# Product-key loop: pair sums and one half's right weights on GpSimd, all low halves on VectorE, turn after the experts

### Which function is being tuned?

```python
# _L0_ffn_ref: product-key expert layer, called twice (before and after the recurrent block)
sim = jnp.einsum('pbnhd,hkpd->pbnhk', q, keys)      # 2 halves x 8 heads x 64 keys
s, i = jax.lax.top_k(sim, k)                        # k = 8
all_scores = (sx[..., :, None] + sy[..., None, :]).reshape(b, n, h, k * k)
all_idx = (ix[..., :, None] * nk + iy[..., None, :]).reshape(b, n, h, k * k)
scores, pk = jax.lax.top_k(all_scores, k)
idx = jnp.take_along_axis(all_idx, pk, axis=-1)
w_down = key_in[idx]; w_up = key_out[idx]           # 4096 experts
o = jnp.einsum('bnd,bnhkd->bnhk', inputs, w_down)
o = jax.nn.gelu(o, approximate=False) * jax.nn.softmax(scores, axis=-1)
return jnp.einsum('bnhk,bnhkd->bnd', o, w_up)
```

### What does the change do?

GpSimd makes the pair sums and both right weightings of half 1 (`right_low`, `right_high`), and its left operands are those of the third quarter instead of the last. VectorE makes all eight low halves; the negative-identity matmul and ScalarE's copy behind it are gone. `turn` stands after `experts` in g = 1 instead of ahead of `build`. The order of VectorE's search operations over the groups is new.

```diff
                 @block.gpsimd
+                    def sums(u):
+                        pool.wait_ge(top_ready, 2 * u + 2)
+                        wait_count(pool, ixy_ready, u)
+                        pool.tensor_tensor(pair, top[:, 0:H, :]..., top[:, H:2 * H, :]..., ALU.add).then_inc(pairs_ready, 1)
+                    def right_low(v, h):
+                        pool.wait_ge(eq_ready, 2 * v + h + 1)
+                        pool.tensor_tensor(cells(right[:, h, 1]), cells(right[:, h, 0]), row(v, 3, h * HM, HM), ALU.mult)
+                    def right_high(v, h):
+                        ...
-                    def last_lefts(v):
+                    def third_lefts(v):
                         pool.wait_ge(catT_ready, v + 1)
-                        wait_count(pool, built, NB * v)
+                        wait_count(pool, built, NB * (v - 1) + 3)
...
-                            if g == 7 and has(t + 2):
-                                last_lefts(t + 2)
+                            if g == 0 and has(t + 1):
+                                right_low(t + 1, 1)
+                                right_high(t + 1, 1)
+                            if g == 2 and has(t + 3):
+                                sums(t + 3)
+                            if g == 4 and has(t + 2):
+                                third_lefts(t + 2)
                 @block.tensor
-                    def subtract(t, g):
-                        pe.matmul(bank(t, g), neg_ident[:], GP[:, g % RING, 0, :], start=False, stop=True, ...)
...
-                            if g == 1 and has(t + 2):
-                                turn(t + 2)
                             if g % 2 == 1 and has(t + 1):
                                 build(t + 1, g // 2)
                             if has(t):
                                 experts(t, g)
+                            if g == 1 and has(t + 2):
+                                turn(t + 2)
...
-                            if has(t) and g - 1 in BY_TENSOR:
-                                subtract(t, g - 1)
                 @block.scalar
-                    def low(t, g):
-                        act.activation(GP[:, g % RING, 1, :], bank(t, g), ACT.Copy).then_inc(low_by_scalar, 1)
                 @block.vector     # order of the group loop, after product(t, g)
-   g=3 bests   g=4 excess picks   g=5 ranks left_hot(v,0)   g=6 choose   g=7 fold_in1 totals right_low(v,0) fold_in2 inverse
+   g=3 picks   g=4 ranks add_x hots   g=5 choose   g=6 right_low(v,0) fold_in1 fold_in2   g=7 right_high(v,0) totals
-                            if has(t) and g not in BY_TENSOR:
+                            if has(t):
                                 low(t, g)
-   then  g=0 left_hot(t+1,2) right_hot(t+1,1)   g=2 right_low(t+1,1) sums   g=3 right_high(t+1,1)   g=5 hots
-         g=6 right_hot(v,0) left_hot(v,1) fold_in0   g=7 halves weights right_high(v,0) indices low_weights
+   then  g=0 right_hot(t+1,1)   g=2 bests   g=3 excess   g=4 left_hot(t+1,3)   g=5 left_hot(v,0) right_hot(v,0) fold_in0
+         g=6 left_hot(v,1) halves   g=7 inverse indices weights low_weights row_stats(t-1)
```

More of the change, by code:

```diff
@@ L473, in peer_ffn @@
             GP = b.sb("GP", [P, RING, 2, JG * P], F16)
-            neg_ident = b.sb("neg_ident", [P, P], F16)
-            BY_TENSOR = (0, 6)
             BANKS = 3
@@ L490, in peer_ffn @@
             cat_ready, cat_turned, catT_ready = b.sem("cat_ready"), b.sem("cat_turned"), b.sem("catT_ready")
-            left_ready, last_left_ready, eq_ready, right_ready, built, A_ready = (
-                b.sem(n) for n in ("left_ready", "last_left_ready", "eq_ready", "right_ready", "built", "A_ready"))
+            left_ready, third_left_ready, eq_ready, right_ready, built, A_ready = (
+                b.sem(n) for n in ("left_ready", "third_left_ready", "eq_ready", "right_ready", "built", "A_ready"))
             o_done, gelu_done, prod_ready, high_ready, prod_used, x_added = (
                 b.sem(n) for n in ("o_done", "gelu_done", "prod_ready", "high_ready", "prod_used", "x_added"))
-            neg_ready, rest_ready, low_by_vector, low_by_scalar = (
-                b.sem(n) for n in ("neg_ready", "rest_ready", "low_by_vector", "low_by_scalar"))
+            low_ready = b.sem("low_ready")
             consts = b.sem("consts")
@@ L516, in bank @@
                 return psO[:, (NG * t + g) % BANKS, :]
[L518 to L526, removed]
             with nc.Block() as block:
@@ L533, in _, with cells, row @@
                               allow_small_or_imprecise_dtypes=True).then_inc(consts, 1)
+                    def cells(ap):
+                        return ap.rearrange("p m (c r) -> p m c r", r=RUN)
+                    def row(v, n, first, tokens, width=NJ):
+                        return (catT[:, v % 2, n, first:first + tokens, :].unsqueeze(2)
+                                .broadcast_to([P, tokens, width // RUN, RUN]))
+                    def sums(u):
+                        pool.wait_ge(top_ready, 2 * u + 2)
+                        wait_count(pool, ixy_ready, u)
+                        pool.tensor_tensor(pair, top[:, 0:H, :].unsqueeze(3).broadcast_to([P, H, K, K]),
+                                          top[:, H:2 * H, :].unsqueeze(2).broadcast_to([P, H, K, K]), ALU.add
+                                          ).then_inc(pairs_ready, 1)
+                    def right_low(v, h):
+                        pool.wait_ge(eq_ready, 2 * v + h + 1)
+                        pool.tensor_tensor(cells(right[:, h, 1]), cells(right[:, h, 0]), row(v, 3, h * HM, HM), ALU.mult)
+                    def right_high(v, h):
+                        pool.wait_ge(eq_ready, 2 * v + h + 1)
+                        pool.tensor_tensor(cells(right[:, h, 0]), cells(right[:, h, 0]), row(v, 2, h * HM, HM), ALU.mult
+                                          ).then_inc(right_ready, 1)
                     pool.wait_ge(consts, 1)
-                    def last_lefts(v):
+                    def third_lefts(v):
                         pool.wait_ge(catT_ready, v + 1)
-                        wait_count(pool, built, NB * v)
+                        wait_count(pool, built, NB * (v - 1) + 3)
                         for n in range(MQ):
-                            ins = pool.tensor_scalar(left[:, 1, HM - MQ + n, :], iota128[:], ixT[:, v % 2, n:n + 1],
+                            ins = pool.tensor_scalar(left[:, 1, n, :], iota128[:], ixT[:, v % 2, n:n + 1],
                                                      None, ALU.is_equal)
-                        ins.then_inc(last_left_ready, 1)
+                        ins.then_inc(third_left_ready, 1)
                     for t in steps:
@@ L591, in experts @@
                             pe.wait_ge(keys_there, 16 * len(KEYS))
-                        wait_low(pe, NG * t + g + 1 - BANKS)
+                        wait_count(pe, low_ready, NG * t + g + 1 - BANKS)
                         for j in range(JG):
@@ L601, in experts @@
                         mm.then_inc(o_done, 1)
-                    def subtract(t, g):
[L605 to L609, removed]
                     def combine(t, g):
-                        wait_low(pe, NG * t + g + 1)
+                        pe.wait_ge(low_ready, NG * t + g + 1)
                         if t == 0 and g == 0 and SPLIT_KEYS:
@@ L630, in build @@
                         h = q // (NB // 2)
-                        if q < NB - 1:
-                            pe.wait_ge(left_ready, (NB - 1) * v + q + 1)
+                        if q == 2:
+                            pe.wait_ge(third_left_ready, v + 1)
                         else:
-                            pe.wait_ge(last_left_ready, v + 1)
+                            pe.wait_ge(left_ready, (NB - 1) * v + min(q, 2) + 1)
                         pe.wait_ge(right_ready, 2 * v + h + 1)
@@ L710, in high @@
                         act.activation(GP[:, g % RING, 0, :], bank(t, g), ACT.Copy).then_inc(high_ready, 1)
-                    def low(t, g):
-                        act.wait_ge(rest_ready, tensor_lows(NG * t + g) + 1)
-                        act.activation(GP[:, g % RING, 1, :], bank(t, g), ACT.Copy).then_inc(low_by_scalar, 1)
                     def copy_cat(v, s):
@@ L723, in copy_cat @@
                             wait_count(act, right_ready, 2 * v - 2)
-                            wait_count(act, last_left_ready, v - 1)
-                        act.activation(ixT[rows, v % 2, :], src[:, 0, P // 2 - MQ:P // 2], ACT.Copy)
+                            wait_count(act, left_ready, (NB - 1) * (v - 1))
+                            wait_count(act, third_left_ready, v - 1)
+                        act.activation(ixT[rows, v % 2, :], src[:, 0, HM:HM + MQ], ACT.Copy)
                         ins = act.activation(catT[rows, v % 2, :, :, :],
@@ L766, in _ @@
                                 act.wait_ge(out_low, PIECES)
[L767 to L770, removed]
                             if has(t):
```

(52 more changed lines are left out.)

### Where does the old version spend its time?

How to read it: one execution, slowest core, us unless ns; L and a number is a source line. 1 busy time by engine, 2 the same in 40 slices (tenths; PEclk the granted TensorE clock), 3 DMA queues, 4 the chain that set the end, 5 groups by cost and what they waited for, 6 DMA issues and landing times. The chain is left out here.

```text
span 2558.2 us, 76322 instructions; the slowest of 8 cores (2544.1 to 2558.2 us)
## 1 busy us (share of the span) xinstructions
PE 2217.6 (87%) x31274; PEld 1617.3 (63%) x31274; DVE 2120.3 (83%) x6934; ACT 1512.1 (59%) x2502; POOL 834.9 (33%) x960
## 2 busy tenths in 40 slices
PE   4379999999999999858999864999999979669996
PEld 3168888888888888724656552888888944322223
DVE  7699999999999998559898758999999556669965
ACT  3567777777776776446666444677777520227771
POOL 2544444444444444212343323444445200010000
PEclk9589999999999999978999977999999989869997
DMA  8401000000000000010000042000000010121101
GB/s 223 125 38 73 7 9 7 7 7 7 7 9 7 7 7 3 19 41 1 1 1 1 1 116 101 7 7 7 7 7 5 3 34 1 36 73 41 40 15 48
DMA packets 63726, 73.73 MB, mean 29 GB/s; under 512 B 30928, under 2 KB 55568, under 8 KB 61968
## 3 DMA queue, kind: packets, MB, share of 16 engines
q1 hardware_dynamic: 63376, 68.84, 9.2%
HBM read 49.64 MB, written 19.19 MB: 27 GB/s over the span
## 5 line engine op out<-in xcount | busy, mean ns | idle before, releaser
L541 POOL TENSOR_SCALAR peer0b_left<-peer0b_iota,peer0b_ixT 128x128 f16<-128x128 f16 x512 | 414.5, 827 | 504.6 <-PE peer0b_psA L643 503.7
L598 PE MATMUL peer0b_psO<-peer_yTp,peer_keyin 128*128 128x128 f16 x6144 | 388.2, 220 | 0.0
L623 PE MATMUL peer0b_psX<-peer_keyout,peer0b_GP 128*128 128x256 f16 x3072 | 376.9, 273 | 0.0
L598 PEld LDWEIGHTS peer0b_psO<-peer_yTp,peer_keyin 128*128 128x128 f16 x6144 | 356.2, 98 | 26.0 <-issue 0.5
L623 PEld LDWEIGHTS peer0b_psX<-peer_keyout,peer0b_GP 128*128 128x128 f16 x3072 | 290.0, 98 | 29.1
L541 POOL TENSOR_SCALAR peer1b_left<-peer1b_iota,peer1b_ixT 128x128 f16<-128x128 f16 x256 | 206.5, 824 | 261.6 <-PE peer1b_psA L643 242.0
L704 ACT ACTIVATE peer0b_psO<-peer0b_psO 128x512 f32<-128x512 f32 x256 | 149.0, 582 | 176.4 <-PE peer0b_psO L598 173.1
L808 DVE TENSOR_TENSOR peer0b_psO<-peer0b_psO,peer0b_A 128x512 f32<-128x512 f32 x256 | 177.5, 693 | 60.6 <-ACT peer0b_psO L704 57.3
L710 ACT ACTIVATE peer0b_GP<-peer0b_psO 128x512 f16<-128x512 f32 x256 | 152.8, 597 | 90.6 <-DVE peer0b_psO L808 90.6
L598 PE MATMUL peer1b_psO<-peer_yTp,peer_keyin 128*128 128x128 f16 x3072 | 194.0, 220 | 0.0
L623 PE MATMUL peer1b_psX<-peer_keyout,peer1b_GP 128*128 128x256 f16 x1536 | 188.3, 273 | 0.0
(11 more groups left out here) (440 smaller groups left out, 4642.5 us busy)
## 6 DMA issues: line engine op xcount, KB each, us to landing
peer_yTp<-yT_scratch SPq DMA_DIRECT2D x48, 128.0 KB, 2.1
all_x<-in_x SPq DMA_DIRECT2D x4, 1024.0 KB, 14.3
peer0a_raw<-in_key_inT SPq DMA_DIRECT2D x16, 256.0 KB, 4.2
yT_scratch<-peer0a_yTh SPq DMA_DIRECT2D x16, 256.0 KB, 4.3
peer0b_raw_out<-in_key_out SPq DMA_DIRECT2D x16, 256.0 KB, 3.2
keys_scratch<-peer_keyin SPq DMA_DIRECT2D x2, 2048.0 KB, 7.7
keys_scratch<-peer_keyout SPq DMA_DIRECT2D x2, 2048.0 KB, 7.3
peer_keyin<-keys_scratch SPq DMA_DIRECT2D x2, 2048.0 KB, 14.5
```

Of the source, the lines that this page charges most:

```text
L541: ins = pool.tensor_scalar(left[:, 1, HM - MQ + n, :], iota128[:], ixT[:, v % 2, n:n + 1], None, ALU.is_equal)
L598: mm = pe.matmul(bank(t, g)[:, j * P:(j + 1) * P], keyin[:, kp, at:at + P], yTp[:, t % RT, yp, h, :], start=(j == 0 and h == 0 and n == 0) ...
L623: mm = pe.matmul(psX[:, t % 2, 0:D], GP[:, g % RING, gp, j * P:(j + 1) * P], keyout[:, kp, jj * D:(jj + 1) * D], start=(jj == 0 and n == 0 ...
```

### What were the times without the change?

| | |
|---|---|
| median of 3 runs | 2562.75 us |
| profiled execution, its own time | 2559.95 us |
| its span on the slowest core | 2558.2 us (cores: 2544.1 to 2558.2) |
| PE busy, whole span | 2217.6 us, 87% |
| DVE busy, whole span | 2120.3 us, 83% |
| ACT busy, whole span | 1512.1 us, 59% |
| POOL busy, whole span | 834.9 us, 33% |
| peer0 loop, final add of each tile | starts 194.6 to 1078.6 us |
| `turn` in 20 steps of peer0 | starts 416.0 to 976.1 us, 29.5 us a step |

### What was predicted before the run?

TensorE's path (28.25 us a step) and VectorE's load (27.5 us) were both taken as 97% full or more; 0.9 us gained in each of 48 steps, 43 us, gave likeliest 2520 us, range 2498 to 2560.

### Did it help?

Run time went down by 2.3%.

The changed kernel took 2502.95 us (median of 4 runs, 2500.13 to 2718.47), the kernel before 2582.94 us in its 4. One of the first four and two of the second were slowed on some cores, and every ratio and every time of a run from here on leaves such executions out. What is left is 2501.1 us against 2560.9 us: ratio 0.977, 95% interval 0.9742 to 0.9799, so 2.3% faster. The profiled execution took 2501.11 us.

A forecast was written before the change was run, and what follows sets the result against it.

The forecast's parts named there:

- The sum of TensorE's path: TensorE, product-key step: two subtractions of 0.22 us go and the turn's wait is hidden, about 1.25 us, leaving 28.25 us.
- the turn's wait: TensorE's 0.81 us wait per step for VectorE's last search result; putting the turn behind the experts should hide it.
- The discount: Small waits between gelu, product and low half stay, so 0.9 us instead of 1.25 in each of 48 steps: 43 us.
- The second loop: Second product-key loop before the change: VectorE read as the fuller engine, 91% against TensorE's 82%, at clock 0.89.
- VectorE's load: VectorE per step: two low halves come, two right weightings and the pair sums go; 28.2 us falls to 27.5.
- 2.4 us for a weighting and 1.2 us for the sums: GpSimd's added work per step, 6 us in all for two weightings and the sums, which it has room for.
- the 1 us to spare: GpSimd's weightings and sums finish roughly 1 us ahead of VectorE's second search, so little wait is expected there.
- the way to a slower kernel that was named: GpSimd and VectorE slow each other, pair sums 1.5 us late per step: about 2590 us; slower by over 2%: 0.07.

### Why was the prediction right, and which step of it missed?

**The main cause.** The kernel became 2.3% faster because TensorE no longer waits for VectorE in a step of the product-key loop (one tile of tokens). TensorE's own work is 28.24 us a step and its busy share rose from 97% to 100%. Two parts of the change are each worth the whole gain when they alone are undone. One is the place of one operand in VectorE's order: VectorE now finishes the weighted right operand of half 0 before the low half of its last group, 1.5 us ahead of the matrix build that reads it. With these three operations alone put back to their old place, the kernel took 2559.6 us, ratio 0.9992 to the kernel before: the whole gain was gone, and TensorE stood 1.15 us a step at that build. In a kernel with GpSimd's share and TensorE's part of the change but VectorE's old order, the same three operations put early cut the time from 2606.6 to 2548.9 us. The other part is what GpSimd took over: with the pair sums and the two weightings back on VectorE the kernel took 2577.4 us, 76 more, with VectorE busy 99.7% of the step. The remaining parts that were tried are needed too, and the parts do not add up: undone alone, the place of the turn (the transposition of a search result on TensorE) costs 28 us and VectorE's two additional low halves 17.5. Which quarter of the left operands GpSimd makes was not tried alone.

**The forecast.** 2520 us (2498 to 2560) was forecast, 2502.95 us measured: the direction and the range held, near the range's lower end. A change within 2% had been given 0.58 and a gain of over 2% only 0.35; 2.3% came. The sum of TensorE's path was right in size, 28.25 us a step forecast and 28.24 measured. That is in part luck: the sum counts the turn's wait as gained by moving the turn, and it was gained only together with a new order on VectorE, for which the sum has no term.

**The step that missed.** The prediction said that putting the turn behind the experts hides its 0.81 us wait. With the turn alone moved the kernel gained 0.5% (2549.3 us), not 39 us. Behind the turn stood a second wait for the same engine: the build came next, and its operand ended at 651.24 us, 0.26 us after TensorE had begun to wait for the turn (650.98 us). The line of before that shows it, core 5:

```profile
650.53 0.71 DVE L851 TENSOR_TENSOR peer0b_right<-peer0b_right,peer0b_catT 128x1024 f16<-128x1024 f16 x1
```

Without the turn the build waited itself, 0.39 us a step, VectorE's waits for gelus stayed, and the step fell by 0.27 us. The prediction took VectorE's new order as given and priced nothing of it; the order, with the quarter that GpSimd builds, was the largest part. With all else as changed but the old order and the old quarter, the kernel took 2606.6 us, slower than before.

| turn moved, all low halves on VectorE | VectorE's order of before | new order |
|---|---|---|
| nothing given to GpSimd | 2609.9 us | 2577.4 us |
| sums and two weightings on GpSimd | 2606.6 us | 2501.1 us |

In the left column 1.6 us less work a step bought 3 us in all, which is within the noise: VectorE spent them waiting for ScalarE (busy 95%, then 90%, of the same 30.74 us step). In the right column 1.8 us less work a step bought 76 us, since VectorE was busy 99.7% there.

**The discount.** The prediction counted 0.9 us a step in place of 1.25, on the ground that the small waits between gelu, product and low half do not vanish. While the search runs they did: VectorE's waits for gelus were 23.8 us in 20 steps before, and from 400 to 960 us after the change VectorE waited for neither a gelu nor a high half. The 9.4 us of such waits up to 1000 us come where the search has ended. The step gained 1.24 us. From first to last add the two loops gained 34 and 15 us on this core, 49 us against the 43 forecast; 17 more lay outside these spans, where the prediction had no term.

**The second loop.** The prediction read VectorE as the fuller engine there, at a clock of 0.89, from the window of 1500 to 1800 us. That window starts ahead of the experts of the second loop. From the first final add on, before the change, TensorE was busy 97% (200.47 of 206 us) and VectorE 96% at a clock of 1.00, as in the first loop; after it TensorE was busy 100% (199.00 of 199 us), also at 1.00. Its steps gained for the same reason, and no faster clock is behind it.

**VectorE's load.** A fall of 0.7 us a step was forecast, to 27.5; it fell from 28.2 to 27.9 us (98.9% of 28.24). The counts were right, the durations were not, among them: the low half went from 667 to 680 ns, the left one-hots from 1211 to 1256 ns. That VectorE is not the bound for all that was shown by giving two low halves back to TensorE and ScalarE: VectorE had 1.1 us a step less to do and the kernel became 17.5 us slower, with TensorE at 300.00 of 300 us. The step grew by 0.33 us, near the 0.44 us of the two subtractions that TensorE got (0.22 us each).

**GpSimd.** The forecast was 2.4 us for a weighting and 1.2 us for the sums, from a row with half the elements; measured 1.93 and 1.07 us. The sums were done about 1.5 us before VectorE could have read them (636.92, with VectorE's low half ending at 638.50), near the 1 us to spare that was forecast. So the way to a slower kernel that was named, late pair sums, did not happen. Another way to a slower kernel showed itself: these parts without the order (2606.6 us).

**Still open.** The other 48 us between the old order with its right operand early (2548.9 us) and the changed kernel (2501.1 us) are not split by a run; they hold the rest of the order and the quarter that GpSimd makes. In the trace of the former TensorE stands 1.04 us a step until ScalarE has written the starting values of the next tile's similarities to PSUM, in that of the changed kernel it does not. The new order also takes one left one-hot, 1.2 us, out of the first group, ahead of the product that this chain goes through; that this is the reason was only read from the order, not tried.

### What carries over to other kernels?

When two engines are both near full and feed each other once in a step, look for where each stands idle in the step, not for the busier one: three operations taken off VectorE were worth nothing clear of noise in its old order and 3% (76 us) in the new one. Before counting a wait as gained, ask what the next instruction behind it needs and when that was ready; here a wait of 0.81 us hid most of another. And undo parts one at a time from the changed kernel as well as adding them one at a time to the old one: the turn was worth 13 us one way and 28 the other.

### What did the runs show of the hardware?

GpSimd multiplied 1024 float16 elements a partition, two operands and broadcasts, in 1.93 us where VectorE took 0.69 us (2.8 times), and added 512 float32 in 1.07 us where VectorE took 0.685 us (1.6 times). The Trainium skill, GPSIMD Engine Reference, section 4.1 Engine selection, says that GpSimd is about twice as slow as VectorE for operations with two inputs; the two cases here lie on either side of that. They differ in size, type and operation at once, and no run tells which of these makes the ratio.

GpSimd's weighting took 1.92 to 1.93 us whether VectorE was 90% busy (the old order) or 99% (the changed kernel). From 400 to 1000 us its left one-hots went from 830 ns before to 859 ns, and VectorE's own left one-hots from 1211 to 1256 ns. The Trainium skill, GPSIMD Engine Reference, section 1 Specifications, says that GpSimd shares its SBUF interfaces with VectorE and contends with instructions that have two inputs there. The runs do not show that GpSimd's larger share caused these 4%. With the same share on GpSimd, and only the three operations on the right operand late, VectorE's one-hots took 1215 ns (GpSimd 63% busy). With that share, the old order and the right operand early they took 1213 ns, and GpSimd's 801 ns. What lengthened them in the changed kernel stays open.
